# Dynamic-weight convolution block: four 64x64 array tiles for every product but one, with new orders

## The edit

The output product of a unit is cut from two 64x128 tiles to four 64x64 tiles, and the sums over groups from one 128x128 tile to two 64x64 ones; only the projection to f keeps its 128x64 tiles. The rest rows of the convolution are no longer one chain of 18 taps on 128 and 64 rows of the array, but two chains of 13 and 14 products on the two row halves, into two banks, for each of the image's halves; a third small copy per image (`upper`) feeds the second chain, and VectorE adds the two banks as it takes them out. The rest rows are now made before the last four units instead of behind them. One unit in six instead of two goes by way of ScalarE and GpSimd. The copy of the main rows out of PSUM and the small write of the features move from VectorE to ScalarE. The sums over groups move ahead of unit 1, and the orders on VectorE, ScalarE and GpSimd change with it. ScalarE still makes both rectified copies of the dynamic weights.

```diff
 CONV_BANKS = (0, 1)
+REST_BANK = 6
...
 SHARED = 4
-OUT_UNITS = ((0, 0, 6), (0, 1, 2), (0, 2, 6), (1, 2, SHARED), (1, 0, 2), (1, 1, 6))
-AIDED = (0, 4)
-DIRECT = (1, 2, 3, 5)
-
-LAST_UNITS = ((0, 2, 2), (1, 2, SHARED), (0, 0, 2), (0, 1, 6), (1, 0, 0), (1, 1, SHARED))
+OUT_UNITS = ((0, 0, 6), (0, 1, 2), (0, 2, 2), (1, 0, SHARED), (1, 2, 6), (1, 1, 2))
+AIDED = (3,)
+
+ORDER = (1, 0, 2, 3, 4, 5)
+DIRECT = tuple(k for k in ORDER if k not in AIDED)
+
+LAST_UNITS = ((0, 2, 6), (1, 2, SHARED), (0, 0, 2), (0, 1, 6), (1, 0, 0), (1, 1, SHARED))
 LAST_AIDED = 2
...
@@ -297,8 +299,8 @@

             def store(n, t):
                 sp.wait_ge(result, results(n, 2 if t == 0 else 5))
-                if aided(n, AIDED[t]):
-                    sp.wait_ge(added, evacuations(n, AIDED[t]))
+                if t == 1 and aided(n, AIDED[0]):
+                    sp.wait_ge(added, evacuations(n, AIDED[0]))
                 sp.dma_start(od[n, :, t, :].rearrange("p (s f) -> p s f", s=2), pixels(n % RING, t)) \
                     .then_inc(stored[n % RING][t], 16)

@@ -327,6 +329,9 @@
                         .then_inc(stacked[u], 16)
                     sp.dma_start(stack[lanes, n % 2, some:STACK_ROWS, :], f[CM:P, n % 2, 1:1 + some, :]) \
                         .then_inc(stacked[u], 16)
+                    if part == 0:
+                        sp.dma_start(upper[CM:P, n % 2], f[0:CM, n % 2, HROWS + 1 - some:HROWS + 1, :]) \
+                            .then_inc(stacked[u], 16)
...
             def add_x(k, n):
                 if inside(n) and n < N - 1 and aided(n, k):
+
+                    pool.wait_ge(wcn_ready, count(min(n + 3, N - 1), 1))
                     add_to_x(n, k, *OUT_UNITS[k])
...
@@ -414,11 +422,11 @@
             f_low(1)
             weights_low(1)
             for i in range(1, N):
+                add_x(3, i - 2)
                 weight_sums(i + 1)
+                weights_low(i + 1)
                 f_low(i + 1)
-                weights_low(i + 1)
-                add_x(0, i - 1)
-                add_x(4, i - 1)
+            add_x(3, N - 2)
             add_x_last()

         @block.scalar
...

                 leave(N - 1, LAST_AIDED, *LAST_UNITS[LAST_AIDED])
+
+            def y_main_out(n):
+                u, lap = n % RING, n // RING
+                if inside(n) and n < N - 1:
+                    act.wait_ge(main_mm, count(n, 1))
+                    nc.scalar.activation(Y[:, n % 2, 0:2 * MAIN].rearrange("p (b f) -> p b f", b=2),
+                                         ps[:, 0:2, 0:MAIN], ACT.Identity).then_inc(y_main, 1)

             def y_main_last():
...
                     nc.scalar.activation(norm[:, n % 2, 1:2], norm[:, n % 2, 0:1], ACT.Sqrt) \
                         .then_inc(std_ready, 1)
+
+            def features(n):
+
+                u, lap = n % RING, n // RING
+                if inside(n):
+                    act.wait_ge(neg_ready, count(n, 1))
+                    act.wait_ge(maxima, count(n, 2 * HALVES, 2 * HALVES))
+                    at = half(u, 0)
+                    room = X[:, at:at + HALVES * 2 * HPAD].rearrange("p (t s f) -> p t s f", t=HALVES, s=2)
+                    nc.scalar.activation(
+                        room[:, :, :, HPIX:HPIX + FEATS],
+                        feats[:, n % 2, :, 0:FEATS].unsqueeze(2).to_broadcast([P, HALVES, 2, FEATS]),
+                        ACT.Identity, bias=neg_mean[:, n % 2, 0:1]).then_inc(feats_read, 1)

             def f_out(n):
...
                 square_sum(0, i + 1)
                 square_sum(1, i + 1)
-                unit(0, i - 1)
                 deviation(i + 1)
+                features(i + 1)
                 channel_mean(0, i + 2)
                 channel_mean(1, i + 2)
                 f_out(i + 1)
-                unit(4, i - 1)
+                y_main_out(i)
                 weights_high(i + 1)
+                unit(3, i - 1)
             square_sum(0, EARLY + 1)
             square_sum(1, EARLY + 1)
             channel_mean(0, EARLY + 2)
             channel_mean(1, EARLY + 2)
             for i in range(EARLY, N):
-                unit(0, i - 1)
                 deviation(i + 1)
+                features(i + 1)
                 square_sum(0, i + 2)
                 square_sum(1, i + 2)
+                channel_mean(0, i + 3)
                 f_out(i + 1)
-                channel_mean(0, i + 3)
+                y_main_out(i)
                 weights_high(i + 1)
-                unit(4, i - 1)
+                unit(3, i - 1)
                 channel_mean(1, i + 3)
             y_main_last()
             unit_last()
...
@@ -671,20 +705,17 @@
                 outer_maxima(t, n)
                 middle_maxima(t, n)

-            def y_main_out(n):
-                u, lap = n % RING, n // RING
-                if inside(n):
-                    dve.wait_ge(main_mm, count(n, 1))
-                    banks = 2 if n < N - 1 else 1
-                    nc.vector.tensor_copy(Y[:, n % 2, 0:banks * MAIN].rearrange("p (b f) -> p b f", b=banks),
-                                          ps[:, 0:banks, 0:MAIN]).then_inc(y_main, 1)
+            def y_main_last():
+
+                dve.wait_ge(main_mm, N)
+                nc.vector.tensor_copy(Y[:, (N - 1) % 2, 0:MAIN], ps[:, CONV_BANKS[0], 0:MAIN]).then_inc(y_main, 1)

             def y_rest_out(n):
                 u, lap = n % RING, n // RING
                 if inside(n):
                     dve.wait_ge(rest_mm, count(n, 1))
-                    nc.vector.tensor_copy(Y[:, n % 2, 2 * MAIN:HPIX], ps[:, rest_bank(n), 0:REST]) \
-                        .then_inc(y_rest, 1)
+                    both = ps[:, REST_BANK:REST_BANK + 2, 0:REST].rearrange("p q f -> p f q")
+                    nc.vector.tensor_reduce(Y[:, n % 2, 2 * MAIN:HPIX], both, AX.X, ALU.add).then_inc(y_rest, 1)

             def variance(n):
                 u, lap = n % RING, n // RING
...
             for i in range(1, N - 1):
-                middle_maxima(0, i + 2)
-                middle_maxima(1, i + 2)
-                features(i + 1)
+                if i > 1:
+                    middle_maxima(1, i + 1)
                 variance(i + 1)
                 if i >= EARLY:
                     negate_mean(i + 2)
                 normalise(i + 1)
+                unit(1, i - 1)
+                middle_maxima(0, i + 2)
+                gains(i + 1)
                 unit(0, i - 1)
-                unit(1, i - 1)
-                gains(i + 1)
                 outer_maxima(0, i + 2)
                 if i < EARLY:
                     negate_mean(i + 2)
                 outer_maxima(1, i + 2)
+                y_rest_out(i)
                 unit(2, i - 1)
                 unit(3, i - 1)
-                y_main_out(i)
                 unit(4, i - 1)
                 unit(5, i - 1)
-                y_rest_out(i)
             unit(1, N - 2)
+            unit(0, N - 2)
             y_rest_out(N - 1)
             unit(2, N - 2)
-            unit(3, N - 2)
+            unit(4, N - 2)
             unit(5, N - 2)
             unit_last(0)
             unit_last(1)
-            y_main_out(N - 1)
+            y_main_last()
             for k in (3, 4, 5):
                 unit_last(k)

...

             def conv_rest(n):

+
                 u, lap = n % RING, n // RING
                 if not inside(n):
                     return
                 pe.wait_ge(dyn_lo_ready, count(n, 1))
                 if n > 0:
-
-                    pe.wait_ge(f_evac, count(min(n + 1, N - 1), 2, 2))
-                if 0 < n < N - 1:
-                    wait_left(pe, n - 1, 3)
-                if n == N - 1:
-                    pe.wait_ge(y_rest, n)
-                pe.wait_ge(stacked[u], (lap + 1) * 64)
-                for w, lanes in ((dyn_hi, slice(0, P)), (dyn_lo, slice(0, CM))):
-                    for tap in range(TAPS):
-                        dy, dx = divmod(tap, K)
-                        for h in range(2):
-                            r = REST_ROWS * h + dy
-                            mm = nc.tensor.matmul(
-                                ps[CM * h:CM * (h + 1), rest_bank(n), 0:REST],
-                                w[lanes, n % 2, tap, :],
-                                stack[lanes, n % 2, r:r + REST_ROWS, LEFT - 1 + dx:LEFT - 1 + dx + SIDE],
-                                start=(w is dyn_hi and tap == 0), stop=(w is dyn_lo and tap == TAPS - 1))
+                    wait_left(pe, n - 1, 0)
+                pe.wait_ge(stacked[u], (lap + 1) * 80)
+
+                def middle(tap, h):
+                    return stack, REST_ROWS * h + tap // K
+
+                def above(tap, h):
+
+                    return (f_hi if h else upper), tap // K
+
+                first, last = range(TAPS // 2 + 1), range(TAPS // 2, TAPS)
+                high = [(dyn_hi, middle, (tap, tap)) for tap in range(TAPS)]
+                tiles = (
+                    high + [(dyn_lo, middle, (TAPS - 1 - tap, tap)) for tap in first[:-1]],
```

(111 more changed lines are left out.)

## The program it belongs to

```python
def ref(x, Wc, bc, Wkk, bkk, Wck, bck, b_ad, Wf, bf):        # x: (32, 256, 48, 48) float32, k = 3, Cm = 64
    f = relu(einsum('oc,nchw->nohw', Wc, x) + bc[None, :, None, None])
    gk1 = relu(mean(x, axis=(2, 3)) @ Wc.T + bc)
    g_kern = (gk1[:, :, None] * Wkk[None, None, :] + bkk[None, None, :]).reshape(N, Cm, k, k)
    xm = x.reshape(N, C, k, H // k, k, W // k).max(axis=(3, 5))
    sk = relu(einsum('oc,nckl->nokl', Wc, xm) + bc[None, :, None, None])
    gs = stack([g_kern, sk], axis=2)
    dynW = relu(einsum('oj,ncjkl->nockl', Wck, gs) + bck[None, :, None, None, None])
    y = vmap(conv_one)(f, dynW) + b_ad[None, :, None, None]   # 3x3, padding 1, per image its own weights
    return einsum('oc,nchw->nohw', Wf, y) + bf[None, :, None, None]

out = x + ref(group_norm(x, 32 groups), ...)
```

## Where the time went without the edit

| | before |
|---|---|
| time, median of 3 | 572.85 us (572.68 to 574.9) |
| profiled execution: its time, its span | 576.09 us, 574.3 us |
| TensorE, busy of the span | 540.4 us (94%) |
| ScalarE | 458.4 us (80%) |
| VectorE | 410.3 us (71%) |
| GpSimd | 404.8 us (70%) |
| DMA, mean over the span | 273 GB/s |
| mean granted clock of TensorE | 0.989 |

### Profiler output for the unedited kernel

One profiled execution on the slowest core, in us unless ns is written; L12 is line 12 of the kernel. 1 busy time (PEld: TensorE's weight loads), 2 busy tenths in 40 slices (PEclk: granted clock), 3 DMA queues, 4 the chain that ended last, 5 costly groups with the idle time before them and its releaser, 6 DMA issues.

```text
span 574.3 us, 15060 instructions
## 1 busy us (share of the span) xinstructions
PE 540.4 (94%) x6224; PEld 273.3 (48%) x6224; DVE 410.3 (71%) x668; ACT 458.4 (80%) x480; POOL 404.8 (70%) x261
## 2 busy tenths in 40 slices
PE   1597899999999999999999999999999999999994
PEld 1244444455555454555544455545454555554552
DVE  5676667777777777777877777777778777877444
ACT  4678888888888888988988889888888988987331
POOL 3334557777877777788777777877777788777773
PEclk9979989999999999999999999999999999999999
DMA  8924557887777778877777887777688877444457
GB/s 341 418 106 175 189 205 295 331 336 281 272 283 278 275 319 336 310 278 275 282 275 291 331 337 286 270 284 280 255 332 336 318 272 281 159 171 175 170 196 309
DMA packets 45843, 156.70 MB, mean 273 GB/s; under 512 B 4176, under 2 KB 12880, under 8 KB 45776
## 3 DMA queue, kind: packets, MB, share of 16 engines
q1 hardware_dynamic: 45776, 155.74, 71.2%
HBM read 75.97 MB, written 75.50 MB: 264 GB/s over the span
## 4 chain that ended last, share of the span: by engine, by line
PE 91%; ACT 2%; DVE 2%; DMA 1%; issue 1%; POOL 1%; DVEq 0%; SPq 0%; ACTq 0%
PE ps L823 33%; PE ps L884 24%; PE ps L874 23%; PE ps L850 9%; PE ps L961 2%; ACT unused L455 2%; DMA X<-x 1%; DVE X L609 1%; POOL dyn_a L390 0%; PE ps L951 0%; ACT f_hi L489 0%; POOL dyn_a L392 0%; POOL dyn_a L387 0%; DVEq L120 0%; POOL dyn_b L388 0%
## 5 line engine op out<-in xcount | busy, mean ns | idle before, releaser
L609 DVE SCALAR_TENSOR_TENSOR X<-ps,out_bias,X 128x960 f32<-128x960 f32 (+1 forms) x131 | 119.2, 922 | 46.0 <-PE ps L884 46.0
L884 PE MATMUL ps<-Y,const 64*128 64x480 f32 (+1 forms) x768 | 148.7, 508 | 1.3 <-DVE Y L679 0.8
L455 ACT ACTIVATE unused<-X,neg_mean 128x2304 bf16<-128x2304 f32 x64 | 141.2, 2208 | 2.3 <-DVE neg_mean L717 2.3
L366 POOL TENSOR_TENSOR X<-X,lone 128x960 f32<-128x960 f32 x61 | 134.5, 2224 | 7.4 <-ACT lone L433 7.4
L467 ACT ACTIVATE unused<-X 128x2304 bf16<-128x2304 f32 x64 | 135.7, 2121 | 4.8 <-DMA X<-x 4.8
L874 PE MATMUL ps<-X,wcn_t 128*64 128x384 f32 (+1 forms) x768 | 135.9, 504 | 2.1 <-DVE wcn_t L708 1.7
L387 POOL TENSOR_TENSOR dyn_a<-const,pool_g 128x576 f32<-128x576 f32 x32 | 36.9, 1152 | 138.8 <-DVE pool_g L632 138.8
L650 DVE TENSOR_REDUCE feats<-X 128x6 f32<-128x1536 f32 x64 | 109.4, 1746 | 6.7 <-DMA X<-x 6.7
L884 PEld LDWEIGHTS ps<-Y,const 64*128 64x128 f32 x768 | 64.2, 186 | 62.2 <-issue 45.9
L433 ACT ACTIVATE lone<-ps,out_bias 128x960 f32<-128x960 f32 x61 | 64.5, 1057 | 33.9 <-PE ps L884 33.9
L874 PEld LDWEIGHTS ps<-X,wcn_t 128*64 128x64 f32 x768 | 53.3, 140 | 76.0 <-issue 60.9
(11 more groups left out here) (69 smaller groups left out, 478.3 us busy)
## 6 DMA issues: line engine op xcount, KB each, us to landing
X<-x SPq DMA_DIRECT2D x64, 1152.0 KB, 8.3
out<-X SPq DMA_DIRECT2D x62, 1152.0 KB, 6.3
stack<-f_hi SPq DMA_DIRECT2D x64, 32.5 KB, 1.9
stack<-f_lo SPq DMA_DIRECT2D x64, 32.5 KB, 5.8
out<-X SPq DMA_DIRECT2D x4, 480.0 KB, 3.2
const<-consts SPq DMA_DIRECT2D x1, 460.0 KB, 8.7
out<-X SPq DMA_DIRECT2D x2, 192.0 KB, 4.7
```

What stands on the lines that cost most here:

```text
L366: nc.gpsimd.tensor_tensor(out, out, unit_lone(t), ALU.add).then_inc(added, 1)
L455: nc.scalar.activation(unused[:, t], pixels(u, t), ACT.Square, scale=1.0 / SIDE, bias=neg_mean[:, n % 2, 1:2], accum_out=feats[:, (n + 1) ...
L609: nc.vector.scalar_tensor_tensor(out=out, in0=unit_psum(piece, bank), scalar=out_bias[:, t:t + 1], in1=out, op0=ALU.add, op1=ALU.add).then ...
L884: mm = nc.tensor.matmul(ps[:, bank + q, col:col + width], wft[lanes, t, :], Y[lanes, n % 2, at:at + width], start=True, stop=True)
```

## Timing with the edit

Faster: a run takes 7.4% less time than it did.

The changed kernel takes 531.49 us (median of 4, 529.98 to 531.74) beside 573.74 us before: a ratio of 0.926, 95% interval 0.923 to 0.929.

The account below looks back on a forecast made before the run. TensorE was taken to bound the kernel until ScalarE takes over. Savings of 0.5 (units), 0.15 (sums) and 0.05 us (statistics), none from the middle rows, made 0.7 us per image, 21 over 30 images: 552 us, range 537 to 570.

Parts of the forecast that it names:

- the price of the middle rows: TensorE, middle rows of the convolution: 36 matmuls become 54 short ones, between 1.2 and 2.7 us, taken as 1.8, no gain.
- Units: TensorE, the six output units per image: from 4.53 us to an estimated 4.0, a saving of 0.5 us.
- Both reasons given: For the output units' saving: fewer changes of tile shape around them, and no more waits behind evacuations.
- Sums over groups: TensorE, sums over groups per image: 0.32 us estimated to halve, saving 0.15 us.
- Statistics earlier: TensorE, at the projection: statistics made one unit earlier may save 0.05 us per image.
- ScalarE's ring: ScalarE, last mean, group sums, variance, deviation: closing this ring adds an estimated 1 us, making 15.4 to 16.1 per image.

## Review

### Why the prediction was wrong

It had the engine, the direction and the units right and the size wrong: 0.7 us an image and 21 us in all forecast, 1.57 us for each turn of the loop (one image) and 42 us in all measured, and the range stopped at 537 us.

- **The main cause of the gain** is on TensorE, which is shown busy throughout in both kernels and takes 14.98 us for a turn in place of 16.55. The tiles are the larger part. The kernel before with the units and the sums over groups on the new tiles, and all else kept, took 556.32 us beside 574.56. The new orders, moved copies and the one unit by way of ScalarE on top of that, with the middle rows still on their old tiles, give 547.14, and the middle rows on four tiles 531.49. With all old tiles and the rest of the change kept the kernel took 578.67 us, 0.75% more than the 574.22 before. As an estimate, three things add up to 1.60 us beside the 1.57 measured: six of a turn's eight changes of tile shape, the places where TensorE goes from products on tiles of one shape to another, are gone (0.95 us, what six changes cost when the units alone are put back); the middle rows (the rest rows of the convolution) need 14 rounds of tiles side by side instead of 18 (0.39 us); and the last four units no longer wait for ScalarE to take f out of PSUM (0.26 us).
- **The step that failed** was the price of the middle rows. The prediction had their 54 short matmuls between 1.2 us (the main rows' pace scaled by columns) and 2.7 us (0.05 us for each, as before), and took 1.8, no gain. They took 1.18 us, the lower price. The 0.05 us was never a price of one matmul: two tiles ran side by side, a pair started every 0.088 us, and two changes of shape were divided among the matmuls as well. With four tiles a round starts every 0.085 us. The term was mis-sized by 0.6 us a turn, and the middle rows put back alone cost just that, 15.57 us a turn in place of 14.98. It is the largest miss of the sum; the other misses are below.
- **Units**: forecast 4.0 us, measured 3.93 (by the pace of 1.81 us for 960 columns the 2,304 columns come to 4.34, not 4.35). Both reasons given held. The last four units fell from 2.72 to 2.46 us with their old tiles in the new orders, because the wait for f went, and to 2.27 with the new tiles; the first two fell from 1.81 to 1.66. Two units with the small sums between them take 1.72 us when all have one shape. With the units put back alone, six changes of shape cost 0.95 us a turn, some 0.16 each.
- **Sums over groups and the convolution term behind them** were under-counted: a saving of 0.15 us was forecast, and the sums went from 0.32 to 0.06 us and the term from 2.00 to 1.88, 0.38 together. One 128x128 product of four columns put back between two units makes the turn 0.37 us longer, for itself and two changes of shape. The Trainium skill, page "TensorEngine Tiling (Array Packing)", section "Key Properties", says that a change of the tiling mode drains the engine; the trace agrees in that the first pair on 64x64 tiles starts 0.19 us after the last on 128x64 tiles, where pairs of one shape start 0.088 us apart, though no view here shows the drain itself.
- **Statistics earlier, 0.05 us at the projection**: no gain there; the projection's piece is 4.06 us before and after.
- **ScalarE's ring** (mean, sums, variance, deviation, each waiting for the one before) was feared at 15.4 to 16.1 us a turn. It came to 14.98, 14.2 of work and 0.79 of waiting. That looks like the bound, as ScalarE waits nowhere else; but with one of its passes moved to GpSimd the turn stayed at 14.98 us and the time at 533.3, so it only keeps step. That copy on ScalarE costs nothing here.
- **The orders** had a share only in the statistics and in the units' waits. Alone they lose 0.75%: with old tiles they take the wait for f away but open two changes of shape more, ten in place of eight, and the turn is 16.61 us. With the old orders and the units' and sums' new tiles the kernel took 556.32 us, with the new orders and the same tiles 547.14. Once TensorE is quicker, units behind the projection wait longer for ScalarE to take f out, and the middle rows put between them cover that. So of this pair 9 us belong to orders, moved copies, the middle rows' second bank and the one unit by way of ScalarE together; which of them was not tried apart.

### What to carry to other kernels

Price short matmuls by the round of tiles that run side by side, not by dividing a stretch by its matmuls: here 54 matmuls in 14 rounds took a third less time than 36 in 18 rounds, two thirds of that by the rounds and the rest by changes of tile shape that went. Where a busy TensorE goes through several tile shapes in a turn, count the changes; in this kernel each cost 0.1 to 0.2 us, and even a product of four columns paid it. A TensorE that is shown busy for the whole of a stretch can still hold such gaps, and short waits too. An engine that is 95% busy and waits at one place only may still be the follower: shorten it and see whether the turn moves.

### What the runs showed that was not expected

Rounds of four 64x64 float16 matmuls of 192 columns, each with its own weight load, start 0.085 us apart, and pairs on two column tiles 0.088 us, so the loads for four tiles cost nothing that shows. The order of TensorE's work had opposite signs with the two kinds of tiles: with old tiles, sums moved from behind two units to between them made the three 0.2 us longer (2.33 beside 2.13 us); with one shape for all, the sums in that same place take 0.06 us.
